# One plain fp32 product of attention weights by values for every graph, and the last graph's store on ScalarE's queue

## The chip, the cores and the metric

The kernel runs on the 8 cores of one Trainium2 chip, each with 8 of the 64 graphs and no traffic between cores. A time is the device time of the slowest core for one execution, in microseconds (us). A core has five engines that run side by side, each with its own queue of instructions, executed in the order written: TensorE (matmul, "PE" in the profile, its weight loads "PEld"), VectorE (DVE), ScalarE (ACT), GpSimd (POOL) and SyncE (SP, which here only issues transfers). They wait for one another by semaphores.

## The reference

Each graph has 128 nodes with 256 features. There are two layers, each followed by a residual sum and a layer norm.

```python
# layer 0: a transition matrix per graph, three hops
alpha = A * exp(leaky_relu(sj + si + ab)); T = alpha / (rowsum(alpha) + 1e-12)
H = sum over k = 0..2 of (T^k X) @ Wk[k] + bk[k];  x = layernorm(x + relu(H))
# layer 1: attention weighted by adj
q = x @ Wq.T + bq; k = x @ Wk.T + bk; v = x @ Wv.T + bv
w = adj * exp(q @ k.T); w = w / rowsum(w)
x = layernorm(x + w @ v)
```

The change concerns the product `w @ v`, with 128 x 128 weights and 128 x 256 values for each graph.

## The kernel before

The 8 graphs of a core are worked on one by one or in pairs (p = 0 to 3, two graphs each). Everything lies on chip; the inputs come by transfers that SP issues at the start, and each finished graph is stored by one transfer.

Most products are made as **split products**: an operand is cast by ScalarE to a reduced format (the "high" part, suffix _hi), VectorE or GpSimd subtracts that from the original (the "low" part, _lo), and TensorE sums three matmuls, high x high, high x low and low x high (`split_product`, its matmuls are on L808). Some products are made **plain**: one fp32 matmul, which the profile shows as two records. Plain are the products of the set-up, those of the first graphs (z_ and u_x for p < 2 and g < 2) and the last product of graphs 6 and 7 (L1018).

The steps of a graph g by name: z_ and u_x, u, h_x, h (layer 0, on TensorE), y1_, stats1_, mean1, var1 (VectorE), rstd1_ (GpSimd, a power), x1_ (the normalized rows), x1_transposes, g_ (keys by the folded query-key matrix; last_g for the last pair, once for each half), vs (scores and values in one product, 386 columns), e_score_ (the exponential of the scores, ScalarE, L471), w (times adj, VectorE L614 or GpSimd L348), **o** (weights by values, L1010 to L1023), den_ (the sum of weights, VectorE L724), den_inv_, o_scale_, y2_ (the residual, L743), stats2_, mean2, var2, rstd2_ (GpSimd, L360), y_out_ (L774 on VectorE, L500 on ScalarE), and the store (L284).

For graphs 0 to 5, o is a split product: ScalarE casts the values (high_v, L482) and the weights (high_wt, L487), VectorE makes the low part of the values (low_v, L705), GpSimd that of the weights (low_wt, L353). The values have two more columns, a one and a zero, so the product's column 256 is the sum of the weights; v_hi and v_lo share their memory with zv_hi and zv_lo of layer 0. For graphs 6 and 7, o is a plain product of w_all and last_v, an fp32 copy that ScalarE makes (copy_last_v, L465), and the sum of the weights comes from a product of its own with a column of ones (den_mm, L1008).

The order of the steps on TensorE, ScalarE, VectorE and GpSimd is written out in one list for each engine (L1026, L504, L778 and L364); an engine that meets a step whose inputs aren't there waits, and all behind it waits too. TensorE runs six matmuls of ones at the start (WARM_UP) and two more (warm_up_later). SP issues the eight stores in the order of the graphs, each when its y_out is set, and then waits until all have landed.

## Time and profile before

| what | value |
|---|---|
| runs shown | 66.58, 66.88, 67.02 us; median 66.88 |
| the profiled execution | 67.05 us, span of its slowest core 65.0 us |
| spans of the 8 cores | 63.8 to 65.0 us |
| busy TensorE, weight loads | 56.3 us (87% of the span), 50.8 us (78%) |
| busy VectorE, ScalarE, GpSimd | 46.6 us (72%), 38.1 us (59%), 24.1 us (37%) |

The span goes from the first to the last instruction of a core, and the profile shows the slowest core. Times in its rows are microseconds from the start of the span. An instruction's row has a start and a duration; for a stream of matmuls, the difference of two starts tells what one costs, since a matmul's own duration overlaps the next one's.

### The profile page before, as it was taken

How to read it: one execution, taken by the hardware profiler on the slowest of the kernel's cores; microseconds unless marked ns; L12 is line 12 of the kernel's file. 1: busy time of each engine (PE TensorE's matmuls, PEld its weight loads, DVE VectorE, ACT ScalarE, POOL GpSimd, SP SyncE). 2: the span in 40 equal slices, each digit the busy share in tenths (PEclk: the TensorE clock that was granted, in tenths of full speed). 3: DMA queues.
4: the chain of work that ended last, by engine and by line, in shares of the span. 5: the costliest groups of instructions: out<-in, count | busy, mean ns of one | idle time of the engine just before them, and what ended most of it. 6: DMA issues, size and time to landing. Idle time of an engine off the chain costs nothing.

```text
span 65.0 us, 1258 instructions; the slowest of 8 cores (63.8 to 65.0 us)
## 1 busy us (share of the span) xinstructions
PE 56.3 (87%) x375; PEld 50.8 (78%) x375; DVE 46.6 (72%) x195; ACT 38.1 (59%) x108; POOL 24.1 (37%) x44
## 2 busy tenths in 40 slices
PE   4999985999999999999999999999999998964000
PEld 1369873889899999999999998999997997931000
DVE  2011239077285898998976996999998799999950
ACT  5200293928895578899499755870389691472400
POOL 6000040611500022604000866993358578305640
PEclk9999999999999999999999999999999999999755
DMA  0879889999998000000000000000002200002253
GB/s 0 168 106 250 226 245 284 342 311 323 272 313 310 24 10 5 5 0 0 0 0 10 0 0 0 0 0 0 0 0 81 86 5 5 0 0 81 86 186 131
DMA packets 5328, 6.28 MB, mean 97 GB/s; under 512 B 679, under 2 KB 3914, under 8 KB 5322
## 3 DMA queue, kind: packets, MB, share of 16 engines
q1 hardware_dynamic: 5322, 6.20, 32.2%
q8 instruction: 3, 0.05, 0.3%
q14 instruction: 3, 0.02, 0.1%
HBM read 5.15 MB, written 1.05 MB: 95 GB/s over the span
## 4 chain that ended last, share of the span: by engine, by line
PE 44%; DVE 26%; DMA 10%; issue 6%; SPq 5%; POOL 4%; POOLq 1%; DVEq 0%
PE layer L808 25%; DMA xt_in<-in_xt 10%; PE vo_banks L808 4%; DVE stats L750 4%; PE layer L886 3%; PE vo_banks L866 3%; DVE y L648 2%; DVE gv_lo L689 2%; DVE y L743 2%; PE xg_bank L808 2%; DVE zv_lo L705 2%; POOL rstd L360 2%; SPq L239 2%; SPq L258 2%; PE xg_bank L968 1%
## 5 line engine op out<-in xcount | busy, mean ns | idle before, releaser
L808 PE MATMUL layer<-w_hi,xt_hi 128*128 128x256 f32 (+1 forms) x36 | 10.6, 296 | 0.0
L808 PE MATMUL layer<-w_lo,xt_hi 128*128 128x256 f32 (+1 forms) x36 | 10.2, 283 | 0.0
L808 PE MATMUL layer<-w_hi,xt_lo 128*128 128x256 f32 (+1 forms) x36 | 10.2, 283 | 0.0
L808 PEld LDWEIGHTS layer<-w_hi,xt_hi 128*128 128x128 f32 x36 | 6.8, 189 | 0.2
L360 POOL TENSOR_TENSOR rstd<-var_eps,minus_half 128x1 f32<-128x1 f32 x8 | 4.5, 576 | 6.5 <-DVE var_eps L760 6.5
L808 PEld LDWEIGHTS layer<-w_hi,xt_lo 128*128 128x128 f32 x36 | 6.8, 189 | 0.0
L808 PEld LDWEIGHTS layer<-w_lo,xt_hi 128*128 128x128 f32 x36 | 6.8, 189 | 0.0
L341 POOL TENSOR_TENSOR rstd<-var_eps,minus_half 128x2 f32<-128x2 f32 x4 | 2.8, 704 | 10.8 <-DVE var_eps L663 10.8
L336 POOL TENSOR_TENSOR x_in<-x,bv_all 128x256 f32<-128x256 f32 x8 | 5.8, 742 | 0.0
L886 PE MATMUL layer<-w_raw,xt_in 128*128 128x258 f32 x16 | 4.1, 390 | 1.1 <-DMA xt_in<-in_xt 1.1
L450 ACT ACTIVATE gv_hi<-xg_bank,u_col 128x256 fp32r<-128x256 f32 x6 | 2.5, 476 | 4.0 <-PE xg_bank L808 4.0
L823 PE MATMUL layer<-ones_bf 128*128 128x512 bf16 x8 | 3.6, 631 | 0.9 <-DVE ones_bf L518 0.9
L886 PEld LDWEIGHTS layer<-w_raw,xt_in 128*128 128x128 f32 x16 | 2.8, 190 | 1.6 <-issue 1.4
L808 PE MATMUL xg_bank<-x1t_hi,m_hi 128*128 128x256 f32 x14 | 4.1, 291 | 0.0
L348 POOL TENSOR_TENSOR w_all<-adjt_in,e_score 128x128 f32<-128x128 f32 x4 | 1.8, 460 | 6.0 <-ACT e_score L471 6.0
L648 DVE SCALAR_TENSOR_TENSOR y<-layer,x_in 128x256 f32<-128x256 f32 x8 | 3.3, 416 | 1.0 <-PE layer L808 0.9
L428 ACT CAST u_hi<-layer 128x256 fp32r<-128x256 f32 x8 | 2.9, 373 | 1.8 <-PE layer L808 1.8
L640 DVE TENSOR_TENSOR u_lo<-layer,u_hi 128x256 fp32r<-128x256 f32 x8 | 3.2, 413 | 1.1 <-ACT u_hi L428 1.1
L808 PE MATMUL xg_bank<-x1t_hi,m_lo 128*128 128x256 f32 x14 | 3.9, 280 | 0.0
L808 PE MATMUL xg_bank<-x1t_lo,m_hi 128*128 128x256 f32 x14 | 3.9, 280 | 0.0
L320 POOL TENSOR_TENSOR xt_lo<-xt_in,xt_hi 128x512 fp32r<-128x512 f32 x2 | 2.6, 1280 | 3.5 <-ACT xt_hi L394 3.5
L399 ACT CAST zv_hi<-layer 128x256 fp32r<-128x256 f32 x8 | 2.8, 376 | 1.7 <-DVE s_cols L591 1.7
(175 smaller groups left out, 189.1 us busy)
## 6 DMA issues: line engine op xcount, KB each, us to landing
x_in<-in_x SPq DMA_DIRECT2D x4, 256.0 KB, 7.6
out<-y SPq DMA_DIRECT2D x8, 128.0 KB, 1.7
wk_raw<-in_Wk SPq DMA_DIRECT2D x3, 256.0 KB, 7.2
xt_in<-in_xt SPq DMA_DIRECT2D x3, 256.0 KB, 7.6
adj_in<-in_adj SPq DMA_DIRECT2D x4, 128.0 KB, 7.1
adjt_in<-in_adjt SPq DMA_DIRECT2D x4, 128.0 KB, 6.9
wv0t_raw<-in_Wv0t SPq DMA_DIRECT2D x1, 256.0 KB, 2.8
w_raw<-in_Wk SPq DMA_DIRECT2D x1, 256.0 KB, 4.3
```

Of the source, the lines that this page charges most:

```text
L320: nc.gpsimd.tensor_tensor(xt_lo[:, p], xt_in[:, p], xt_hi[:, p].bitcast(F32), ALU.subtract).then_inc(xt_lo_set[p], 1)
L336: nc.gpsimd.tensor_tensor(x_in[:, p, i], x1[:, p, i], bv_all[:], ALU.add).then_inc(x1_bv_set, 1)
L341: nc.gpsimd.tensor_tensor(rstd1[:, p], var_eps1[:, p], minus_half[:], ALU.pow).then_inc(rstd1_set, 1)
L360: nc.gpsimd.tensor_tensor(rstd2[:, p, i:i + 1], var_eps2[:, p, i:i + 1], minus_half[:, 0:1], ALU.pow).then_inc(rstd2_set, 1)
L399: nc.scalar.copy(zv_hi[:, p, i, 0:D], z_of(g)).then_inc(z_hi_set, 1)
L428: nc.scalar.copy(u_hi[:, p, i], u_of(g)).then_inc(u_hi_set, 1)
L640: nc.vector.tensor_tensor(u_lo[:, p, i], u_of(g), u_hi[:, p, i].bitcast(F32), ALU.subtract).then_inc(u_lo_set, 1)
L648: nc.vector.scalar_tensor_tensor(out=y[:, p, i], in0=h_of(g), scalar=0.0, in1=x_in[:, p, i], op0=ALU.max, op1=ALU.add).then_inc(y1_set, 1)
L750: nc.vector.bn_stats(stats2[:, p, i], y[:, p, i]).then_inc(stats2_set, 1)
L808: last = mm(to, s, m, start=start and n == 0, stop=stop and n == len(terms) - 1, skip_group_check=True)
L823: mm(layer0[:, LAYER0_BANKS - 1], ones_bf[:].to_broadcast([128, 128]), ones_bf[:].to_broadcast([128, BANK]), start=True, stop=True)
L886: last = mm(layer0_of(g)[:, 0:Z_COLS], xt_in[:, p, i, c], w2_raw[:, c], start=(c == 0), stop=(c == C - 1), skip_group_check=True)
```

## The change

- o is one plain fp32 matmul for every graph, of w_all and a new tensor v_full: 257 columns for graphs 0 to 5 (256 values and a one, which gives the sum of the weights), 256 for the last two.
- high_v and copy_last_v now write v_full in fp32. high_wt, low_wt and low_v are gone, and with them wt_hi, wt_lo and last_v.
- The store of graph 7 is issued from ScalarE's queue, which then waits for all stores, as SP does.
- The four lists of steps are written anew.

```diff
--- before.py
+++ after.py
@@ -98,7 +98,6 @@

         s_cols = sb("s_cols", [128, PAIRS, PG, 2])
         zv_hi, zv_lo = (sb(n, [128, PAIRS, PG, V_COLS], F32R) for n in ("zv_hi", "zv_lo"))
-        v_hi, v_lo = zv_hi, zv_lo
         leaky, alpha = (sb(n, [128, PAIRS, PG, N]) for n in ("leaky", "alpha"))
         row_sum, row_sum_eps, row_inv = (sb(n, [128, PAIRS, PG]) for n in ("row_sum", "row_sum_eps", "row_inv"))
         t_hi, t_lo = (sb(n, [128, PAIRS, PG, N], F32R) for n in ("t_hi", "t_lo"))
@@ -113,10 +112,9 @@


         x1t_hi, x1t_lo = (sb(n, [128, PAIRS, C, PG, N], F32R) for n in ("x1t_hi", "x1t_lo"))
-        last_v = sb("last_v", [128, PG, D])
+        v_full = sb("v_full", [128, PAIRS, PG, D + 1])
         gv_hi, gv_lo = (sb(n, [128, GV_RING, C, PG, VS_COLS], F32R) for n in ("gv_hi", "gv_lo"))
         e_score, w_all = (sb(n, [128, PAIRS, PG, N]) for n in ("e_score", "w_all"))
-        wt_hi, wt_lo = (sb(n, [128, PAIRS, PG, N], F32R) for n in ("wt_hi", "wt_lo"))
         e_c, den, den_inv, o_scale = (sb(n, [128, PAIRS, PG]) for n in ("e_c", "den", "den_inv", "o_scale"))
         stats2 = sb("stats2", [128, PAIRS, PG, 6])
         mean_var2 = sb("mean_var2", [128, PAIRS, PG, 2])
@@ -279,7 +277,7 @@
             for p in range(1, PAIRS):
                 load_adjt(p)

-            for g in range(GRAPHS):
+            for g in range(GRAPHS - 1):
                 sp.wait_ge(y_out_set[g], 1)
                 sp.dma_start(out[g // PG, :, g % PG], y[:, g // PG, g % PG]).then_inc(stored, 16)
             sp.wait_ge(stored, 16 * GRAPHS)
@@ -347,12 +345,6 @@
                 pool.wait_ge(e_score_set, g + 1)
                 nc.gpsimd.tensor_tensor(w_all[:, p, i], adjt_in[:, p, i], e_score[:, p, i], ALU.mult).then_inc(w_set[g], 1)

-            def low_wt(g):
-                p, i = g // PG, g % PG
-                pool.wait_ge(wt_hi_set, g + 1)
-                nc.gpsimd.tensor_tensor(wt_lo[:, p, i], w_all[:, p, i], wt_hi[:, p, i].bitcast(F32),
-                                        ALU.subtract).then_inc(wt_lo_set[g], 1)
-
             def rstd2_(g):

                 p, i = g // PG, g % PG
@@ -361,10 +353,10 @@
                                         ALU.pow).then_inc(rstd2_set, 1)


-            low_first_x(1); low_x(1); low_w(0); rstd1_(0); low_x(3); rstd1_(1); w(1); x1_bv_(0); x1_bv_(1)
-            x1_bv_(2); rstd1_(2); low_wt(0); low_wt(1); x1_bv_(3); x1_bv_(4); x1_bv_(5); low_v_weights(1)
-            rstd2_(0); rstd1_(3); rstd2_(1); w(3); low_wt(2); low_wt(3); w(4); w(5); low_wt(4); low_wt(5)
-            x1_bv_(6); rstd2_(2); x1_bv_(7); rstd2_(3); rstd2_(4); rstd2_(5); rstd2_(6); rstd2_(7)
+            low_first_x(1); low_x(1); low_w(0); rstd1_(0); low_x(3); rstd1_(1); w(1); rstd1_(2); x1_bv_(0)
+            x1_bv_(1); x1_bv_(2); x1_bv_(3); x1_bv_(4); low_v_weights(1); rstd2_(0); rstd1_(3); w(3)
+            x1_bv_(5); x1_bv_(6); x1_bv_(7); w(4); w(5); rstd2_(1); rstd2_(2); rstd2_(3); rstd2_(4)
+            rstd2_(5); rstd2_(6); rstd2_(7)

         @block.scalar
         def _(act):
@@ -462,7 +454,7 @@

                 i = g % PG
                 act.wait_ge(vs_mm, g + 1)
-                nc.scalar.copy(last_v[:, i], values_of(g, 0, D)).then_inc(v_hi_set, 1)
+                nc.scalar.copy(v_full[:, g // PG, i, 0:D], values_of(g, 0, D)).then_inc(v_hi_set, 1)

             def e_score_(g):

@@ -479,12 +471,7 @@
             def high_v(g):
                 p, i = g // PG, g % PG
                 act.wait_ge(vs_mm, g + 1)
-                nc.scalar.copy(v_hi[:, p, i, 0:D], values_of(g, 0, D)).then_inc(v_hi_set, 1)
-
-            def high_wt(g):
-                p, i = g // PG, g % PG
-                wait_for(act, w_set, g)
-                nc.scalar.copy(wt_hi[:, p, i], w_all[:, p, i]).then_inc(wt_hi_set, 1)
+                nc.scalar.copy(v_full[:, p, i, 0:D], values_of(g, 0, D)).then_inc(v_hi_set, 1)

             def x1_(g):

@@ -501,26 +488,28 @@
                                      scale=rstd2[:, p, i:i + 1]).then_inc(y_out_set[g], 1)


-            high_first_x(0); high_z(0); high_first_x(1); high_w(2); high_w(1); high_z(1); high_x(1)
-            leaky_(0); e(0); high_z(2); high_z(3); t_rows_(0); high_w(0); high_t(0); leaky_(1); e(1)
-            high_u(0); high_u(1); high_x(2); h_bias(0); h_bias(1); t_rows_(1); high_t(1); high_m()
-            high_u(2); high_u(3); h_bias(2); h_bias(3); high_v_weights(0); high_x(3); high_x1t(0); leaky_(2)
-            e(2); high_v_weights(1); high_z(4); high_z(5); high_z(6); t_rows_(2); high_g(0); high_t(2)
-            x1_(3); high_u(4); high_u(5); leaky_(3); h_bias(4); h_bias(5); e(3); high_x1t(1); high_z(7)
-            e_score_(0); e_score_(1); t_rows_(3); high_wt(0); high_wt(1); high_v(0); high_v(1); high_t(3)
-            high_g(1); high_u(6); x1_(5); high_u(7); h_bias(6); h_bias(7); high_x1t(2); high_g(2); y_out_(0)
-            e_score_(2); high_wt(2); e_score_(3); high_v(2); high_v(3); high_v(4); high_x1t(3); high_wt(3)
-            e_score_(4); e_score_(5); high_v(5); high_wt(4); high_wt(5); high_last_g(0); high_last_g(1)
-            e_score_(6); copy_last_v(6); copy_last_v(7); e_score_(7); y_out_(2); y_out_(3); y_out_(4)
+            high_w(2); high_first_x(0); high_z(0); high_z(1); leaky_(0); e(0); high_x(1); high_first_x(1)
+            t_rows_(0); high_w(1); high_w(0); high_z(2); high_z(3); high_t(0); leaky_(1); e(1); high_u(0)
+            high_u(1); high_m(); h_bias(0); high_x(2); t_rows_(1); h_bias(1); high_t(1); high_v_weights(0)
+            high_u(2); high_u(3); h_bias(2); h_bias(3); high_x(3); high_z(4); high_z(5); high_x1t(0)
+            leaky_(2); e(2); t_rows_(2); high_z(6); high_z(7); high_t(2); high_g(0); x1_(3); leaky_(3)
+            high_u(4); high_u(5); e(3); e_score_(0); h_bias(4); h_bias(5); high_x1t(1); t_rows_(3)
+            e_score_(1); high_v_weights(1); high_t(3); high_g(1); high_v(0); x1_(5); high_v(1); high_u(6)
+            high_u(7); h_bias(6); h_bias(7); high_x1t(2); high_g(2); e_score_(2); e_score_(3); high_v(2)
+            high_v(3); high_x1t(3); y_out_(0); e_score_(4); e_score_(5); high_v(4); high_v(5)
+            high_last_g(0); high_last_g(1); e_score_(6); copy_last_v(6); e_score_(7); copy_last_v(7)
+            y_out_(2); y_out_(3); y_out_(4)
+
+            act.wait_ge(y_out_set[GRAPHS - 1], 1)
+            nc.scalar.dma_start(out[PAIRS - 1, :, PG - 1], y[:, PAIRS - 1, PG - 1]).then_inc(stored, 16)
+            act.wait_ge(stored, 16 * GRAPHS)

         @block.vector
         def _(dve):
             nc.vector.memset(ones_bf[:], 1.0).then_inc(ones_set, 1)
             nc.vector.memset(v_raw[:, :, V_COLS - 1:V_COLS], 0.0)

-            nc.vector.memset(v_hi[:, :, :, D:D + 1].bitcast(F32), 1.0)
-            nc.vector.memset(v_hi[:, :, :, D + 1:D + 2].bitcast(F32), 0.0)
-            nc.vector.memset(v_lo[:, :, :, D:D + 2].bitcast(F32), 0.0)
+            nc.vector.memset(v_full[:, :, :, D:D + 1], 1.0)
             nc.vector.memset(ones_r[:].bitcast(F32), 1.0).then_inc(ones_set, 1)

             def score_columns():
@@ -698,19 +687,6 @@
                     out=gv_lo[:, q, c, :, 0:N], in0=last_g_of(c), scalar=u_col[:, c:c + 1],
                     in1=gv_hi[:, q, c, :, 0:N].bitcast(F32), op0=ALU.add, op1=ALU.subtract).then_inc(g_lo_set, 1)

-            def low_v(g):
-                p, i = g // PG, g % PG
-                dve.wait_ge(v_hi_set, g + 1)
-                dve.wait_ge(e_c_set, g + 1)
-                nc.vector.tensor_tensor(v_lo[:, p, i, 0:D], values_of(g, 0, D), v_hi[:, p, i, 0:D].bitcast(F32),
-                                        ALU.subtract).then_inc(v_lo_set, 1)
-
-            def low_wt(g):
-                p, i = g // PG, g % PG
-                dve.wait_ge(wt_hi_set, g + 1)
-                nc.vector.tensor_tensor(wt_lo[:, p, i], w_all[:, p, i], wt_hi[:, p, i].bitcast(F32),
-                                        ALU.subtract).then_inc(wt_lo_set[g], 1)
-
             def den_(g):

                 p, i = g // PG, g % PG
@@ -775,27 +751,26 @@
                                         ALU.subtract, ALU.mult).then_inc(y_out_set[g], 1)


-            score_columns(); score_constants(); s_columns(0); low_z(0); s_columns(1); low_first_x(0)
-            low_w(2); low_w(1); s_columns(2); s_columns(3); low_z(1); alpha_(0); row_sum_eps_(0)
-            row_inv_(0); low_z(2); low_z(3); split_biases(); low_t(0); low_u(0); low_u(1); alpha_(1)
-            row_sum_eps_(1); row_inv_(1); low_x(2); y1_(0); low_t(1); stats1_(0); y1_(1); stats1_(1)
-            mean1(0); low_u(2); mean1(1); var1(0); low_u(3); attention_columns(); s_columns(4); s_columns(5)
-            x1_(0); x1_(1); y1_(2); low_m(); stats1_(2); low_x1t(0); mean1(2); y1_(3); alpha_(2)
-            s_columns(6); row_sum_eps_(2); row_inv_(2); stats1_(3); mean1(3); var1(1); low_z(4); low_z(5)
-            x1_(2); s_columns(7); low_z(6); shift1(3); low_t(2); low_g(0); low_v_weights(0); low_u(4)
-            low_u(5); alpha_(3); low_x1t(1); row_sum_eps_(3); low_z(7); row_inv_(3); w(0); y1_(4)
-            stats1_(4); mean1(4); y1_(5); stats1_(5); low_v(0); low_v(1); mean1(5); var1(2); low_t(3)
-            x1_(4); shift1(5); low_g(1); low_u(6); den_(0); low_u(7); den_inv_(0); den_(1); den_inv_(1)
-            o_scale_(0); o_scale_(1); y2_(0); y2_(1); low_x1t(2); stats2_(0); y1_(6); stats1_(6); y1_(7)
-            mean2(0); var2(0); stats1_(7); mean1(6); mean1(7); stats2_(1); var1(3); shift2(0); mean2(1)
-            low_g(2); w(2); var2(1); x1_(6); x1_(7); low_v(2); low_v(3); y_out_(1); den_(2); low_x1t(3)
-            den_inv_(2); o_scale_(2); y2_(2); low_v(4); stats2_(2); low_v(5); mean2(2); low_last_g(0)
-            den_(3); low_last_g(1); var2(2); den_(4); den_(5); den_inv_(3); den_inv_(4); den_inv_(5)
-            o_scale_(3); o_scale_(4); o_scale_(5); y2_(3); y2_(4); y2_(5); w(6); stats2_(3); shift2(2)
-            den_(6); stats2_(4); den_inv_(6); mean2(3); mean2(4); o_scale_(6); w(7); var2(3); var2(4)
-            stats2_(5); den_(7); y2_(6); den_inv_(7); mean2(5); shift2(3); o_scale_(7); stats2_(6)
-            shift2(4); var2(5); y2_(7); mean2(6); stats2_(7); var2(6); y_out_(5); mean2(7); var2(7)
-            y_out_(6); y_out_(7)
+            score_columns(); score_constants(); s_columns(0); s_columns(1); low_z(0); low_z(1); low_w(2)
+            alpha_(0); row_sum_eps_(0); row_inv_(0); low_first_x(0); low_w(1); s_columns(2); s_columns(3)
+            low_z(2); low_z(3); low_t(0); split_biases(); low_u(0); alpha_(1); row_sum_eps_(1); low_u(1)
+            row_inv_(1); attention_columns(); low_m(); low_x(2); low_t(1); y1_(0); stats1_(0); y1_(1)
+            low_u(2); stats1_(1); mean1(0); mean1(1); var1(0); low_u(3); s_columns(4); s_columns(5); x1_(0)
+            x1_(1); y1_(2); stats1_(2); low_z(4); low_z(5); y1_(3); low_x1t(0); alpha_(2); s_columns(6)
+            row_sum_eps_(2); row_inv_(2); stats1_(3); mean1(2); mean1(3); s_columns(7); var1(1); x1_(2)
+            low_t(2); shift1(3); low_g(0); low_v_weights(0); low_u(4); low_u(5); low_z(6); low_z(7)
+            alpha_(3); row_sum_eps_(3); row_inv_(3); w(0); low_x1t(1); y1_(4); stats1_(4); y1_(5)
+            stats1_(5); mean1(4); mean1(5); var1(2); low_t(3); shift1(5); x1_(4); low_g(1); low_u(6)
+            low_u(7); den_(0); den_(1); den_inv_(0); o_scale_(0); y2_(0); stats2_(0); low_x1t(2); mean2(0)
+            var2(0); den_inv_(1); y1_(6); y1_(7); stats1_(6); mean1(6); stats1_(7); o_scale_(1); y2_(1)
+            mean1(7); shift2(0); var1(3); low_g(2); x1_(6); x1_(7); stats2_(1); w(2); mean2(1); den_(2)
+            low_x1t(3); den_(3); den_inv_(2); den_inv_(3); o_scale_(2); o_scale_(3); y2_(2); y2_(3)
+            stats2_(2); stats2_(3); mean2(2); var2(1); var2(2); mean2(3); low_last_g(0); low_last_g(1)
+            den_(4); y_out_(1); den_inv_(4); den_(5); var2(3); o_scale_(4); den_inv_(5); shift2(2)
+            o_scale_(5); y2_(4); y2_(5); w(6); stats2_(4); stats2_(5); mean2(4); w(7); var2(4); mean2(5)
+            shift2(3); den_(6); den_(7); den_inv_(6); var2(5); den_inv_(7); o_scale_(6); o_scale_(7)
+            shift2(4); y2_(6); y2_(7); stats2_(6); stats2_(7); mean2(6); var2(6); y_out_(5); mean2(7)
+            var2(7); y_out_(6); y_out_(7)

         @block.tensor
         def _(pe):
@@ -1010,27 +985,23 @@
             def o(g):

                 p, i = g // PG, g % PG
-                if g >= LAST:
-                    pe.wait_ge(w_set[g], 1)
-                    pe.wait_ge(v_hi_set, g + 1)
-                    pe.wait_ge(e_score_set, g + 1)
-                    pe.wait_ge(e_c_set, g + 1)
-                    mm(vo_of(g)[:, 0:D], w_all[:, p, i], last_v[:, i], start=True, stop=True).then_inc(o_mm, 1)
-                    return
-                wait_for(pe, wt_lo_set, g)
-                pe.wait_ge(v_lo_set, g + 1)
-                split_product(vo_of(g)[:, 0:V_COLS], [(wt_hi[:, p, i], wt_lo[:, p, i])],
-                              [(v_hi[:, p, i], v_lo[:, p, i])], True, True).then_inc(o_mm, 1)
-
-
-            warm_up_later(); score_weights(); score_bias(); z_(0); c_product(); z_(1); u_x(0); spread_s(0)
+                columns = D if g >= LAST else D + 1
+                pe.wait_ge(w_set[g], 1)
+                pe.wait_ge(v_hi_set, g + 1)
+                pe.wait_ge(e_score_set, g + 1)
+                pe.wait_ge(e_c_set, g + 1)
+                mm(vo_of(g)[:, 0:columns], w_all[:, p, i], v_full[:, p, i, 0:columns], start=True,
+                   stop=True).then_inc(o_mm, 1)
+
+
+            score_weights(); c_product(); score_bias(); z_(0); z_(1); warm_up_later(); spread_s(0); u_x(0)
             z_(2); z_(3); m_products(); t_transposes(0); spread_s(1); u_x(1); u(0); u(1); u_x(2)
             bias_product(); u_x(3); h_x(0); h(0); t_transposes(1); h_x(1); h(1); u(2); u(3); z_(4); z_(5)
-            h_x(2); h(2); spread_s(2); x1_transposes(0); h_x(3); h(3); z_(6); g_(0); z_(7); t_transposes(2)
+            h_x(2); h(2); h_x(3); x1_transposes(0); spread_s(2); h(3); z_(6); z_(7); g_(0); t_transposes(2)
             u_x(4); u_x(5); u(4); u(5); spread_s(3); x1_transposes(1); vs(0); vs(1); h_x(4); h(4); h_x(5)
-            h(5); t_transposes(3); g_(1); u_x(6); u(6); u_x(7); u(7); o(0); o(1); x1_transposes(2); h_x(6)
-            h(6); h_x(7); h(7); g_(2); vs(2); vs(3); vs(4); x1_transposes(3); o(2); vs(5); last_g(0)
-            last_g(1); o(3); o(4); o(5); vs(6); vs(7); den_mm(6); o(6); den_mm(7); o(7)
+            h(5); g_(1); t_transposes(3); u_x(6); u_x(7); u(6); u(7); o(0); o(1); x1_transposes(2); h_x(6)
+            h(6); h_x(7); h(7); g_(2); vs(2); vs(3); vs(4); x1_transposes(3); o(2); o(3); vs(5); last_g(0)
+            last_g(1); o(4); o(5); vs(6); vs(7); den_mm(6); o(6); den_mm(7); o(7)


 def kernel(**inputs):
```

## Rows read from the trace of the kernel before

**Rows 1.** Windows: stretch, length, busy us (instructions) of each engine, clock, DMA share, GB/s.

```profile
17.00:36.50 19.50, 19.50 (x155) 19.19 (x155) 15.97 (x63) 15.52 (x45) 3.46 (x6) 1.00 0.21 69
36.50:53.34 16.84, 16.78 (x126) 16.01 (x126) 15.30 (x56) 10.98 (x36) 11.42 (x20) 1.00 0.05 17
53.34:57.00 3.66, 3.48 (x25) 3.27 (x23) 3.66 (x20) 1.21 (x5) 2.35 (x4) 1.00 0.01 2
57.00:62.90 5.90, 1.55 (x7) 0.74 (x6) 5.32 (x29) 2.36 (x6) 2.77 (x5) 0.84 0.26 89
```

**Rows 2.** Timeline of TensorE, plain and split products: start, duration, line, operands, count.

```profile
11.31 1.98 PE L886 MATMUL layer<-w_raw,xt_in 128*128 128x258 f32 x8 [0.73 <-DMA xt_in<-in_xt]
13.13 1.91 PE L866 MATMUL vo_banks<-wk_raw,wq_raw 128*128 128x258 f32 x8
14.88 0.28 PE L871 MATMUL vo_banks<-wk_raw 128*128 128x1 f32 x2
...
41.45 0.28 PE L808 MATMUL vo_banks<-zv_hi,wt_hi 128*128 128x258 f32 x1
...
42.17 0.60 PE L968 MATMUL xg_bank<-ident,x 128*128 128x128 f32 x4
```

**Rows 3.** Chain of waits: start, length, what.

```profile
49.70 0.43 POOL wt_lo L353
...
62.42 0.41 DVE y L774
```

**Rows 4.** Timeline of TensorE around its waits.

```profile
39.62 0.28 PE L808 MATMUL layer<-w_hi,xt_lo 128*128 128x256 f32 x1
39.90 0.39 PE L808 MATMUL layer<-zv_hi,t_hi 128*128 128x256 f32 x1
...
42.63 0.39 PE L808 MATMUL layer<-w_hi,xt_hi 128*128 128x256 f32 x1
...
49.51 0.60 PE L968 MATMUL sp_bank<-ident,x 128*128 128x128 f32 x4
50.17 0.39 PE L808 MATMUL vo_banks<-zv_hi,wt_hi 128*128 128x258 f32 x1
...
53.18 0.28 PE L808 MATMUL vo_banks<-zv_hi,wt_hi 128*128 128x258 f32 x1
...
54.61 0.41 PE L808 MATMUL layer<-gv_hi,x1t_hi 128*128 128x386 f32 x1 [0.18 <-DVE gv_lo L697]
```

**Rows 5.** Groups by line and form: busy us, mean ns, idle time before.

```profile
L353 POOL TENSOR_TENSOR wt_lo<-w_all,wt_hi 128x128 fp32r<-128x128 f32 x6 | 2.7, 468 | 1.0 <-ACT wt_hi L487 0.9
L487 ACT CAST wt_hi<-w_all 128x128 fp32r<-128x128 f32 x6 | 1.7, 300 | 0.3 <-DVE w_all L614 0.3
L705 DVE TENSOR_TENSOR zv_lo<-vo_banks,zv_hi 128x256 fp32r<-128x256 f32 x4 | 1.5, 415 | 0.2 <-ACT zv_hi L482 0.2
```

**Rows 6.** Timelines of ScalarE and VectorE, from the last pair's keys on.

```profile
53.39 0.47 ACT L458 ACTIVATE gv_hi<-sp_bank,u_col 128x256 fp32r<-128x256 f32 x1
57.00 0.37 ACT L465 COPY last_v<-layer 128x256 f32<-128x256 f32 x1 [0.37 <-PE layer L808]
57.27 0.28 ACT L471 ACTIVATE e_score<-layer 128x128 f32<-128x128 f32 x1
...
53.99 0.47 DVE L697 SCALAR_TENSOR_TENSOR gv_lo<-sp_bank,u_col,gv_hi 128x256 fp32r<-128x256 f32 x1
...
57.91 0.28 DVE L614 TENSOR_TENSOR w_all<-adjt_in,e_score 128x128 f32<-128x128 f32 x1
...
58.74 0.16 DVE L724 TENSOR_TENSOR den<-sp_bank,e_c 128x1 f32<-128x1 f32 x1
```

**Rows 7.** Timeline of SP's queue at the end, and the stores' time to landing.

```profile
62.34 0.33 SPq L284 DMA_DIRECT2D out<-y  x1
62.86 0.33 SPq L284 DMA_DIRECT2D out<-y  x1
...
DMA to landing us min/median/max: 1.7/1.7/2.9
```

## The prediction

> **What bounds the kernel now.** I read the windows first. From 17.00 to 53.34 us the row of TensorE is full: 19.50 of 19.50 us and then 16.78 of 16.84 us [rows 1]. TensorE starts that run on a transfer (z_(2) at 11.31 us waits for xt_in), so nothing done earlier moves its start [rows 2]. VectorE is the second full engine: 15.30 of 16.84 us in the same stretch, all 3.66 us from 53.34 to 57.00 us, and 5.32 of 5.90 us after that, where TensorE has 1.55 us [rows 1]. The chain of waits names VectorE lines from 36.5 us on, with ScalarE and GpSimd steps between, such as wt_lo at 49.70 us [rows 3]; but TensorE has next to no idle time beside that chain, so the chain shows a tie. I therefore price the middle by what TensorE must execute plus its visible waits, and the end by the way from vs_(6) over the last softmax weights to the last y_out on VectorE (62.42 us plus 0.41) [rows 3] and its store.
>
> **What is removed.** Six casts wt_hi of 300 ns on ScalarE, six differences wt_lo of 468 ns on GpSimd and six differences of the values on VectorE, 415 ns each for the four of this shape (the other two differ only in the bank) [rows 5]. That is 1.8, 2.8 and 2.5 us, by start-to-start times somewhat less. None of it is TensorE's. While TensorE is full it is worth only the waits that it causes there; at the end VectorE's part counts in full.
>
> **One product.** Two split products take 42.17 - 41.45 = 0.72 us, 0.36 each. For a plain fp32 product I take the eight records of 258 columns, (14.88 - 13.13) / 8 = 0.219 us, two records to a product: 0.44 us [rows 2]. So the plain product is 0.08 us longer, 0.48 us for six. The Trainium skill ("FP8 and Floating Point Precision", TensorE Precision Notes) counts true fp32 as four passes through the array, which against the three of the split would be 0.36 x 4 / 3 = 0.48 us and an estimate of +0.72 us for the six. The row says +0.48 us, and the sum goes by the row; by the rule the term of the middle below would be 0.12 us larger.
>
> **Start, to 36.5 us.** All four orders change here, but TensorE's instructions are the same ones, and z_(2) still waits for its transfer. warm_up_later now fills the hole ahead of it (0.73 us of idle time) [rows 2]. What can come is a new wait: h_x(1) has t_rows_(1) and h_bias(1) close ahead of it, z_(7) has y1_(3). Lower end 0 (there is hardly an idle moment to win), upper end +0.3 us, the length of the largest wait TensorE has now (39.62 to 39.90 us, less one natural spacing of 0.12, with 0.1 us more until the following matmul) [rows 4]. I take +0.1 us.
>
> **Middle, 36.5 us to the last matmul of last_g(1)** (next start 53.18 us) [rows 4].
> - Products: o(0) to o(2) are 3 x 0.08 = +0.24 us. o(3) moves from behind last_g to ahead of vs(5): +0.44 us whole. Changing from plain back to split matmuls costs some 0.1 us wherever it occurs, as the slower first spacing at 39.90 or 42.63 us hints, but the transposes stand there already, so its number here is the same. Sum +0.68 us.
> - Waits gone: u(6) waits for t_lo(3) at 39.90 us. The new order puts u_x(6) and u_x(7) ahead of it, and t_transposes(3) behind g_(1), so VectorE has 1.4 us for it: -0.26 us. x1_transposes(3) to o(2) takes 50.17 - 49.51 = 0.66 us, the same four transposes earlier take 42.63 - 42.17 = 0.46 us [rows 2, 4]; the rest is the wait for wt_lo(2) [rows 3], which is no longer made: -0.2 us.
> - A wait that can come: ScalarE now runs x1_(5) and high_v(1) ahead of high_u(6), and h_x(6) needs u_lo(6) and its bias. o(0), o(1) and x1_transposes(2) cover it with about 1.3 us. 0 to +0.3 us, I take +0.1 us.
>
> Together +0.3 us: last_g(1) is issued by 53.5 us. Next in line for o(2) to o(5) are w on GpSimd and the plain copy of the values on ScalarE. w(4) and w(5) now stand behind three x1_bv_; their products stand behind last_g, so that should stay covered. If not, TensorE stands still where it would anyhow wait for gv_lo.
>
> **From last_g(1) to vs(6).** Today 54.61 - 53.18 = 1.43 us: cast on ScalarE at 53.39 us, VectorE's difference at 53.99 us although the cast ended at 53.86 us [rows 4, 6]. Only that 0.13 us can go, as o(4) and o(5) (0.88 us plus 0.1 us of change) fit into the time. -0.1 us.
>
> **From vs(6) to den(7).** Today 58.74 - 54.61 = 4.13 us. ScalarE copies last_v(7) from 57.00 us and only then makes e_score(7) at 57.27 us; w(7) waits for VectorE's queue until 57.91 us and ends at 58.19 us; den(7) follows 0.55 us later [rows 4, 6]. After: e_score(7) comes ahead of the copy, so it starts 2.39 us behind vs(6) and ends at 2.67; w(7) 0.04 + 0.28 us; den(7) 0.55 us: 3.54 us. VectorE must be free then: y2_(3), stats2_(3) and the small work of graph 3 now come ahead of low_last_g, which the freed 2.5 us allow. -0.6 us; bounds 0 (VectorE's queue still late) and -0.7.
>
> **From den(7) to the end.** The same work in another order: y2, statistics, two powers in a row on GpSimd, y_out. 0 +- 0.15 us.
>
> **The store.** SP's issue for graph 6 is over at 62.34 + 0.33 = 62.67 us, and that of graph 7 begins at 62.86 us, 0.03 us behind the end of y_out [rows 3, 7]. SP is free, so a second issuer saves nothing. No row shows a store from ScalarE. Lower end 0. Upper end: as late as the slowest store landed, 2.9 instead of 1.7 us [rows 7], +1.2 us. I take 0, as the other stores land after about 1.7 us. Behind ScalarE's new wait stands nothing but its wait for all stores; y_out_(4) is ahead of it.
>
> **Sum.** +0.1 + 0.3 - 0.1 - 0.6 + 0 + 0 = -0.3 us. The profiled execution took 67.05 us (span 65.0 us and 2.05 us around it), 0.17 us above the median of 66.88 us. 67.05 - 0.3 is 66.75 us, and against the median 66.6 us.
>
> **The rivals.**
> 1. VectorE, not TensorE, sets the middle (the chain speaks for it, the full row of TensorE against it). Then neither the start nor the middle gets longer, since TensorE's extra time hides behind VectorE's lost 2.5 us, and the end loses the 0.6 us and another 0.3 us of backlog behind den(7): 0.1 + 0.3 us of costs fall away, and -0.1 - 0.6 - 0.3 = -1.0 us stand: 65.9 us.
> 2. Slower: TensorE's queue decides and the end gives nothing back. The place is o(2) and o(3), ahead of vs(5) and last_g: +0.68 us in the middle without either wait recovered, -0.1 us up to vs(6), 0 for the end because w(7) still stands behind VectorE's statistics: +0.58 + 0.1 = +0.7 us, 67.6 us. It decides when VectorE starts w(7) more than 0.6 us after e_score(7) is done. For it: w(7) stands late in the new order too, behind stats2_(4) and stats2_(5). Against it: the freed VectorE time lies just ahead.
> 3. The last store lands late from the new queue: -0.3 + 1.2 = +0.9 us, 67.8 us. Against it: the median store of before lands in 1.7 us [rows 7].
> 4. The half of the change that moves the store does nothing, which is already the forecast's assumption and costs it nothing.
>
> **How the numbers follow.** Forecast 0.52, rival 1 0.26, rival 2 0.15, rival 3 0.07. About 1% is what can be told from no change here, so the limits are 66.21 and 67.55 us. The forecast's own range is 66.1 to 67.0 us (the bounds of its waits), a tenth of it faster by over 1%. Faster: 0.05 + 0.25 = 0.30. Slower: half of rival 2 and nearly all of rival 3, 0.13. Within 1%: 0.57. The range 65.8 to 67.5 us takes in rival 1 and most of rival 2 and leaves out about 0.2.
>
> **What would show it.** Plain products at 0.22 us a record; last_g(1)'s last matmul some 0.3 us later and vs(6) some 0.2 us later than now; den(7) 0.4 us earlier and 3.5 us after vs(6); SP idle, and ScalarE's issue right behind the last y_out with a landing of 1.7 us. It is wrong if TensorE shows new gaps ahead of h_x(1), z_(7) or h_x(6), if w(7) starts well after e_score(7), or if vs(6) comes earlier than now.

## The result, and the profile after

The changed kernel takes 67.59 us (median of 5 runs, 67.32 to 67.80), the kernel before 66.85 us beside it (5 runs, 66.55 to 67.02): 1.0101 times as long, 95% interval 1.0062 to 1.0140. That is 1 us over the forecast and above the range. All ratios here are against the kernel before on the same chip and leave out disturbed executions, above all those over 1.5% above the fastest of their kernel.

The profiled execution took 67.32 us, the shortest of the five; in the other four the slowest core needs 65.6 to 66.0 us. Its cores differ more than those before (63.8 to 65.0 us):

```profile
core 0: 64.3 us, clock 0.968
...
core 4: 65.5 us, clock 0.965
...
core 6: 65.1 us, clock 0.985
```

Six cores need 64.0 to 64.6 us, two need 65.1 and 65.5 us, and the slowest sets the time. So the first thing to compare is a late core with an early one. TensorE's timeline from the start, core 4:

```profile
0.93 2.74 PE L798 MATMUL layer<-ones_bf 128*128 128x512 bf16 x6 [0.93 <-DVE ones_bf L509]
3.76 2.08 PE L815 MATMUL sp_bank<-cols,wv0t_raw 128*128 128x128 f32 x8
5.63 0.85 PE L830 MATMUL vo_banks<-cols 128*128 128x1 f32 x4
6.34 1.20 PE L823 MATMUL xg_bank<-cols 128*128 128x128 f32 x4
7.34 3.09 PE L861 MATMUL layer<-w_raw,xt_in 128*128 128x258 f32 x8
10.26 0.59 PE L798 MATMUL layer<-ones_bf 128*128 128x512 bf16 x2
10.77 0.40 PE L879 MATMUL sp_bank<-ident,s_cols 128*128 128x128 f32 x2
11.01 1.13 PE L896 MATMUL layer<-wk_raw,xt_in 128*128 128x256 f32 x4
11.98 0.82 PE L861 MATMUL layer<-w_raw,xt_in 128*128 128x258 f32 x3
```

The same view of core 0:

```profile
0.93 2.74 PE L798 MATMUL layer<-ones_bf 128*128 128x512 bf16 x6 [0.93 <-DVE ones_bf L509]
3.81 1.95 PE L815 MATMUL sp_bank<-cols,wv0t_raw 128*128 128x128 f32 x8
5.60 0.50 PE L830 MATMUL vo_banks<-cols 128*128 128x1 f32 x4
5.96 0.69 PE L823 MATMUL xg_bank<-cols 128*128 128x128 f32 x4
7.22 1.98 PE L861 MATMUL layer<-w_raw,xt_in 128*128 128x258 f32 x8 [0.56 <-DMA xt_in<-in_xt]
9.04 0.59 PE L798 MATMUL layer<-ones_bf 128*128 128x512 bf16 x2
...
10.75 1.69 PE L861 MATMUL layer<-w_raw,xt_in 128*128 128x258 f32 x7
```

Read the starts. c_product (L830) takes 0.71 us on core 4 and 0.36 us on core 0, twice as long; z_(0) and z_(1) (L861, the row of eight) take 2.92 us to the next start on core 4 and 1.82 us on core 0. On core 4 TensorE still runs at the lower of its two levels (1.2 instead of 2.4 GHz), after the same six matmuls of ones and the same score_weights; core 0 is at the upper one. Core 4's row at 11.98, z_(2), names no transfer: it starts when TensorE's own queue gets to it. Before, that start was 11.31 us and a transfer set it [rows 2]. Core 6, the other late one, also has a hole ahead of score_weights, which waits for the transfer of cols:

```profile
4.19 2.07 PE L815 MATMUL sp_bank<-cols,wv0t_raw 128*128 128x128 f32 x8 [0.52 <-DMA cols<-in_columns]
```

The clock columns don't show the level: core 6 has a higher mean than most, and the windows (stretch, length, busy us of each engine, granted clock, DMA share, GB/s) read 1.00 for this stretch on core 4, and for the same work on core 0:

```profile
7.30:9.70 2.40, 2.40 (x8) 1.93 (x7) 0.44 (x3) 1.16 (x4) 0.00 (x0) 1.00 0.84 238
...
7.20:9.04 1.84, 1.82 (x9) 1.52 (x10) 0.16 (x1) 1.43 (x4) 0.00 (x0) 1.00 1.01 254
```

The level is read from the spacing of rows.

Most of the rest came nearly as forecast. Core 4, the products and their neighbours on TensorE:

```profile
42.05 1.03 PE L993 MATMUL vo_banks<-v_full,w_all 128*128 128x257 f32 x4
42.91 0.60 PE L943 MATMUL xg_bank<-ident,x 128*128 128x128 f32 x4
43.49 0.39 PE L783 MATMUL layer<-w_hi,xt_hi 128*128 128x256 f32 x1
...
50.40 0.60 PE L943 MATMUL sp_bank<-ident,x 128*128 128x128 f32 x4
50.84 1.03 PE L993 MATMUL vo_banks<-v_full,w_all 128*128 128x257 f32 x4
...
54.19 1.03 PE L993 MATMUL layer<-v_full,w_all 128*128 128x257 f32 x4
55.62 0.41 PE L783 MATMUL layer<-gv_hi,x1t_hi 128*128 128x386 f32 x1 [0.40 <-DVE gv_lo L686]
```

From 36.50 us to the last but one of these rows TensorE's row is full, as before [rows 1]:

```profile
36.50:54.19 17.69, 17.69 (x131) 16.99 (x130) 15.20 (x56) 10.57 (x34) 10.54 (x16) 1.00 0.03 8
```

Two plain products take 42.91 - 42.05 = 0.86 us; o(2) follows its transposes after 0.44 us; the last row is vs(6). Then the end, on ScalarE (e_score(7), the store) and VectorE (w(7), den(7), the last two y_out), with SP's last issue between:

```profile
58.01 0.28 ACT L463 ACTIVATE e_score<-layer 128x128 f32<-128x128 f32 x1 [0.36 <-PE layer L783]
58.39 0.29 DVE L603 TENSOR_TENSOR w_all<-adjt_in,e_score 128x128 f32<-128x128 f32 x1
59.23 0.16 DVE L700 TENSOR_TENSOR den<-sp_bank,e_c 128x1 f32<-128x1 f32 x1 [0.23 <-PE sp_bank L983]
62.42 0.93 DVE L750 TENSOR_SCALAR y<-y,mean_var,rstd 128x256 f32<-128x256 f32 x2 [0.16 <-POOL rstd L352]
62.86 0.33 SPq L282 DMA_DIRECT2D out<-y  x1
63.39 0.37 ACTq L504 DMA_DIRECT2D out<-y  x1
```

The slowest cores before and after, step by step:

| stretch | before | after | difference | forecast |
|---|---|---|---|---|
| start of z_(2) | 11.31 | 11.98 | +0.67 | 0 |
| z_(2) to what follows last_g(1) | 41.87 | 42.21 | +0.34 | +0.4 (its +0.1 from the start term) |
| from there to vs(6) | 1.43 | 1.43 | 0 | -0.1 |
| vs(6) to den(7) | 4.13 | 3.61 | -0.52 | -0.6 |
| den(7) to the end of y_out | 4.09 | 4.12 | +0.03 | 0 |
| end of y_out to the end of the span | 2.15 | 2.15 | 0 | 0 |

The sum is +0.52 us, the difference of the spans (65.5 and 65.0 us).

### The profile page after: what moved, and what is told of

The parts are those of the page before. It is cut to its first block, busy times and chain, and to the rows that moved or that the text cites. A ratio compares the mean times of both kernels' runs of the same rounds, so it can differ in the third digit from the quotient of the medians.

```text
span 65.5 us, 1227 instructions; the slowest of 8 cores (64.0 to 65.5 us)
## 1 busy us (share of the span) xinstructions
PE 58.1 (89%) x369; PEld 51.7 (79%) x369; DVE 45.7 (70%) x187; ACT 36.3 (55%) x102; POOL 21.9 (33%) x38
## 4 chain that ended last, share of the span: by engine, by line
PE 73%; DVE 14%; DMA 4%; issue 2%; POOL 1%; ACT 1%; POOLq 1%; SPq 1%; DVEq 0%
PE layer L783 31%; PE layer L861 7%; PE vo_banks L783 7%; PE xg_bank L783 6%; DMA cols<-in_columns 4%; PE sp_bank L815 3%; DVE y L719 3%; DVE stats L726 3%; PE layer L896 3%; PE vo_banks L841 3%; PE xg_bank L943 2%; PE xg_bank L823 2%; PE vo_banks L993 1%; PE vo_banks L846 1%; DVE gv_lo L686 1%
## 5 line engine op out<-in xcount | busy, mean ns | idle before, releaser
L861 PE MATMUL layer<-w_raw,xt_in 128*128 128x258 f32 x16 | 5.0, 468 | 0.0
L299 POOL TENSOR_TENSOR xt_lo<-xt_in,xt_hi 128x256 fp32r<-128x256 f32 x1 | 1.0, 968 | 11.7 <-ACT xt_hi L366 11.7
L861 PEld LDWEIGHTS layer<-w_raw,xt_in 128*128 128x128 f32 x16 | 3.9, 252 | 0.7
L410 ACT ACTIVATE alpha<-alpha,row_inv 128x128 f32<-128x128 f32 x8 | 2.8, 395 | 1.3 <-DVE row_inv L612 1.3
```

Of the source, the lines that this page charges most:

```text
L410: last = nc.scalar.activation(alpha[:, p, g], alpha[:, p, g], ACT.Copy, scale=row_inv[:, p, g:g + 1])
L861: last = mm(layer0_of(g)[:, 0:Z_COLS], xt_in[:, p, i, c], w2_raw[:, c], start=(c == 0), stop=(c == C - 1), skip_group_check=True)
```

## The experiments

**Theory 1:** with two warm-up matmuls fewer ahead of score_weights, the clock rises late on some cores, and that costs the time. **Rivals:** the new lists or the store from ScalarE's queue cost it. The lines in the diffs are the start of TensorE's list unless said otherwise.

**The warm-ups back in front.**

```diff
-score_weights(); c_product(); score_bias(); z_(0); z_(1); warm_up_later(); spread_s(0); u_x(0)
+warm_up_later(); score_weights(); c_product(); score_bias(); z_(0); z_(1); spread_s(0); u_x(0)
```

> The changed kernel with its two later warm-up matmuls put back ahead of score_weights, all else as changed. Theory 1 (clock): the loss is z_(0) and z_(1) at the lower clock level on those cores where TensorE was short of work at about 3.7 us. With eight warm-ups in one run z_(0) and z_(1) take about 2 us of 8 records on every core (0.22 us a record, not 0.36), z_(2) starts at 11.0 to 11.4 us, and the kernel comes out 0.2 to 0.5 us faster than before, ratio 0.993 to 0.997. Theory 2 (plain product): the longer products in the middle are the loss; then nothing but the start moves and the ratio stays at 1.005 to 1.010. Theory 3 (other order at the start: c_product ahead of score_bias, u_x(0) behind spread_s(0), ScalarE's and VectorE's lists): z_(2) stays late, at 11.7 us or later, ratio about 1.01.

66.74 us, ratio 0.9934 (0.9915 to 0.9954). Core 4, TensorE:

```profile
0.93 3.59 PE L798 MATMUL layer<-ones_bf 128*128 128x512 bf16 x8 [0.93 <-DVE ones_bf L509]
4.32 1.66 PE L815 MATMUL sp_bank<-cols,wv0t_raw 128*128 128x128 f32 x8
5.81 0.50 PE L830 MATMUL vo_banks<-cols 128*128 128x1 f32 x4
...
10.96 0.82 PE L861 MATMUL layer<-w_raw,xt_in 128*128 128x258 f32 x3
```

c_product's row is 0.50 us long, as on the early core above (0.85 us on the late one), and z_(2) starts 1.02 us earlier than in the changed kernel. On cores 2 and 5 c_product still runs at the lower level (0.72 and 0.69 us to the next start), but no core does so in z_(0) and z_(1). This one move takes the ratio from 1.0101 to 0.9934.

**The same move, in the kernel before.**

```diff
-warm_up_later(); score_weights(); score_bias(); z_(0); c_product(); z_(1); u_x(0); spread_s(0)
+score_weights(); score_bias(); z_(0); c_product(); z_(1); warm_up_later(); u_x(0); spread_s(0)
```

> The kernel before with only its two later warm-up matmuls moved behind z_(1), where the change puts them; products, lists and stores as before. Theory 1 (clock): some of the eight cores run z_(0) and z_(1) at about 0.36 us a record and start z_(2) 0.5 to 0.9 us late; since the slowest core counts, ratio 1.008 to 1.013. Theory 2 (plain product) and theory 3 (other order at the start): nothing changes beyond 0.1 us, ratio 0.998 to 1.002.

Ratio 1.0031 (1.0006 to 1.0055): the direction is right, the size is short. One core of the profile is late (z_(2) at 11.87 us), where the changed kernel had two. The ratio rests on six of twelve executions; in the other six single cores need 66 to 68 us, and more late ones may be among them. By this ratio six matmuls in front are not the whole cause.

**The mended kernel with its last store on SP again** (the start of the first experiment kept):

```diff
-            for g in range(GRAPHS - 1):
+            for g in range(GRAPHS):
...
-            act.wait_ge(y_out_set[GRAPHS - 1], 1)
-            nc.scalar.dma_start(out[PAIRS - 1, :, PG - 1], y[:, PAIRS - 1, PG - 1]).then_inc(stored, 16)
-            act.wait_ge(stored, 16 * GRAPHS)
```

> The kernel with the warm-ups first and the last store issued by SP again, so that only the product and the lists differ from before. If a store from ScalarE's queue costs or gains nothing (as the prediction took it), this is within 0.1 us of the kernel with the warm-ups first. If its own queue costs something at the end (up to 1.2 us by the bound), this is that much faster, and the time from the last y_out's end to the end of the span falls below 2.15 us.

0.9937 (0.9914 to 0.9961) beside 0.9934: the store's queue is worth nothing that can be told.

**The plain product alone:** the kernel before with the changed o and v_full, its lists with only high_wt, low_wt and low_v struck out, its start and its store kept. Of ScalarE's list, as an example:

```diff
-            e_score_(2); high_wt(2); e_score_(3); high_v(2); high_v(3); high_v(4); high_x1t(3); high_wt(3)
+            e_score_(2); e_score_(3); high_v(2); high_v(3); high_v(4); high_x1t(3)
```

> The kernel before with the plain product and the removed casts and differences, but with the old lists (the steps that are gone simply struck out), the old warm-ups and the last store on SP. It tells what the product is worth without the new lists. By the prediction's terms: o(0) to o(5) cost 6 x 0.08 = 0.5 us on TensorE, the waits ahead of u(6) stays and that ahead of o(2) goes (0.2 us), the differences of the values no longer hold VectorE (2.5 us). If TensorE sets the middle: vs_(6) starts 0.1 to 0.3 us later than 54.61 us and the end is 0 to 0.3 us earlier: ratio 0.995 to 1.000. If VectorE sets the middle: vs_(6) starts earlier and the ratio is 0.985 to 0.993. If the product itself is the loss: 1.003 to 1.008.

0.9938 (0.9915 to 0.9962), as good as the mended kernel. The new lists bring nothing that can be told beyond the plain product. The expectation missed: the ratio lies between its two ranges, and the way there is another one than under the new lists. From z_(2) to vs(6) this kernel takes 42.8 to 43.0 us on six of its eight cores (43.2 and 43.3 us on two), the kernel before 43.2 to 43.7 us, the changed one 43.6 to 43.8 us on seven of eight. So under the old lists the middle got some 0.45 us shorter although TensorE's products are longer: the wait ahead of u(6) went without a new order, that ahead of o(2) too, and vs(6) no longer waits for gv_lo. From vs(6) to the end of y_out it then takes 8.49 us, before 8.23 us, in the changed kernel 7.73 us. The new lists move the gain from the middle to the end, and the sum is about the same.

The next four ran on another chip. **The changed kernel again:**

> The changed kernel as it is, beside the kernels below on one chip. Theory 1 (clock): in the profile one or more of the eight cores runs z_(0) and z_(1) at 0.3 to 0.4 us a record, starts z_(2) 0.4 us or more after the others and is the slowest; ratio 1.005 to 1.014 again. If the first comparison was an accident of its chip: ratio below 1.000 and no such core.

1.0104 (1.0046 to 1.0162), three cores late in the profile.

**Seven in front, one later,** in the changed kernel:

```diff
-WARM_UP, WARM_UP_LATER = 6, 2
+WARM_UP, WARM_UP_LATER = 7, 1
```

> The changed kernel with seven warm-ups ahead of score_weights and one behind z_(1), instead of six and two. Theory 1 (clock): the one matmul of 0.43 us helps in part: late cores are rarer than with six, ratio between that of the changed kernel and the 0.993 of the one with eight first, about 1.000. If it is the hole of 0.1 us between the sixth warm-up and score_weights that counts, not the amount of work, the seventh closes it and the ratio is 0.993 like with eight.

Two kinds of execution: three of 66.50 to 66.57 us, and four of 67.62 to 67.91 us in which one to three cores need 65.8 us or more. The ratio, 0.9961 (0.9914 to 1.0008), is of the first kind alone, so it says nothing of the late ones. The expectation's own number, about 1.000, is not tested by it. Late cores are rarer (6 of 56 spans are 65.1 us or longer, against 26 of 72 in the changed kernel's two series), but still there, all of them at 65.8 us or more.

**Ten in front, none later,** with the list of the first experiment:

```diff
-WARM_UP, WARM_UP_LATER = 6, 2
+WARM_UP, WARM_UP_LATER = 6, 4
```

> Ten warm-ups ahead of score_weights (they end at about 5.2 us), none behind z_(1). Theory 1 (clock): every core is at the higher level when z_(0) comes, but score_weights starts 0.8 us later; as z_(2) has about 0.4 us of slack on its way, the start loses up to 0.4 us: ratio 0.993 to 0.999. If eight still left some cores late, ten is the better one: ratio below 0.992.

0.9966 (0.9947 to 0.9985), all six executions within 66.65 to 66.76 us, no core late (0 of 48). Its slowest core, TensorE:

```profile
0.93 4.45 PE L798 MATMUL layer<-ones_bf 128*128 128x512 bf16 x10 [0.93 <-DVE ones_bf L509]
5.17 1.85 PE L815 MATMUL sp_bank<-cols,wv0t_raw 128*128 128x128 f32 x8
```

score_weights starts 0.85 us later than with eight, and no gain over eight can be told.

**A better end?** The plain product under the old lists, with two steps moved up: e_score_(7) ahead of copy_last_v(7) on ScalarE, w(7) ahead of den_(6) and stats2_(4) on VectorE.

```diff
-e_score_(6); copy_last_v(6); copy_last_v(7); e_score_(7)
+e_score_(6); copy_last_v(6); e_score_(7); copy_last_v(7)
...
-den_(6); stats2_(4); den_inv_(6); mean2(3); mean2(4); o_scale_(6); w(7); var2(3); var2(4)
-stats2_(5); den_(7); y2_(6); den_inv_(7); mean2(5); shift2(3); o_scale_(7); stats2_(6)
-shift2(4); var2(5); y2_(7); mean2(6); stats2_(7); var2(6); y_out_(5); mean2(7); var2(7)
+w(7); den_(6); stats2_(4); den_inv_(6); mean2(3); mean2(4); o_scale_(6); var2(3); var2(4); den_(7)
+y2_(6); den_inv_(7); stats2_(5); o_scale_(7); mean2(5); shift2(3); y2_(7); var2(5); stats2_(6)
+shift2(4); mean2(6); stats2_(7); var2(6); y_out_(5); mean2(7); var2(7)
```

> The plain product with the old lists, and only the tail in the order of the change: e_score_(7) ahead of copy_last_v(7), w(7) ahead of den_(6) and stats2_(4). If TensorE's wait for w(7) sets the end, den_(7) comes 0.5 us earlier and the kernel gains as much again: ratio 0.985 to 0.988. If VectorE is simply full to the end, the moved work comes back behind den_(7) and the ratio stays at 0.992 to 0.995.

66.32 us, 0.9903 (0.9865 to 0.9942), between the two ranges expected: it beats both kernels. Whether it beats the plain product alone, which ran on another chip, is asked below.

**Why did the kernel before lose less by the late warm-ups?** In the kernel before, c_product stands behind z_(0), in the changed one ahead of score_bias. The last four runs share a third chip. **The kernel before with the changed start:**

```diff
-warm_up_later(); score_weights(); score_bias(); z_(0); c_product(); z_(1); u_x(0); spread_s(0)
+score_weights(); c_product(); score_bias(); z_(0); z_(1); warm_up_later(); u_x(0); spread_s(0)
```

> The kernel before, with TensorE's list beginning as in the changed kernel: score_weights, c_product, score_bias, z_(0), z_(1), warm_up_later. The version with only warm_up_later moved measured 1.003 and not the 1.008 to 1.013 forecast. Theory 1 (only the two warm-ups missing ahead of score_weights count): 1.001 to 1.005 as there. Rival (c_product ahead of score_bias and z_(0) makes the late clock more frequent, so it is a second cause): 1.008 to 1.015, and at least two cores in the profile with z_(0) and z_(1) at some 3 us together instead of 2.

1.0143 (1.0095 to 1.0191), three late cores. The latest, TensorE:

```profile
6.23 0.85 PE L855 MATMUL vo_banks<-cols 128*128 128x1 f32 x4
...
7.94 3.06 PE L886 MATMUL layer<-w_raw,xt_in 128*128 128x258 f32 x8
...
12.35 0.82 PE L886 MATMUL layer<-w_raw,xt_in 128*128 128x258 f32 x3
```

**The changed kernel with c_product alone put back behind z_(0):**

```diff
-score_weights(); c_product(); score_bias(); z_(0); z_(1); warm_up_later(); spread_s(0); u_x(0)
+score_weights(); score_bias(); z_(0); c_product(); z_(1); warm_up_later(); spread_s(0); u_x(0)
```

> The changed kernel with c_product alone put back behind z_(0); warm_up_later stays behind z_(1). Theory 1: as the changed kernel, 1.008 to 1.014. Rival (c_product's place is a second cause): between, 0.996 to 1.004, with at most one core late in the profile.

1.0036 (1.0002 to 1.0070), one late core:

```profile
7.11 1.93 PE L861 MATMUL layer<-w_raw,xt_in 128*128 128x258 f32 x4
8.83 0.80 PE L830 MATMUL vo_banks<-cols 128*128 128x1 f32 x4
9.49 1.12 PE L861 MATMUL layer<-w_raw,xt_in 128*128 128x258 f32 x4
...
12.16 0.38 PE L861 MATMUL layer<-w_raw,xt_in 128*128 128x258 f32 x1
```

Theory 1 falls as the only cause. With six in front, the old place of c_product gives 1.0031 and 1.0036 in the two kernels, the new one 1.0143 and 1.0101 or 1.0104. In the changed kernel alone the intervals still overlap; the two runs on this chip have 4 of 80 spans of 65.4 us or longer with the old place (this run) and 9 of 32 with the new one. Both kernels point the same way, so I take c_product's place as the second cause; by what it acts no run shows. With eight in front it does no harm that can be told, as the first experiment shows.

**The old lists again, and with the new end again:**

> Plain product under the old lists, again, beside the next one on one chip: 0.992 to 0.996 as measured.

> The same with the last scores' exponential and w(7) moved up. If that move is worth what the two chips showed, 0.003 below the run ahead of it: 0.988 to 0.992. If VectorE, full to the end, gives it all back: the same as the run ahead of it within 0.002.

0.9937 (0.9905 to 0.9969) and 0.9893 (0.9853 to 0.9932). The difference is there again, this time on one chip, but the intervals overlap, and the profiles don't bear it out. The slowest core of each, first without and then with the new end: vs(6), w(7), den(7) and the last two y_out, for the first also z_(2).

```profile
10.88 1.98 PE L861 MATMUL layer<-w_raw,xt_in 128*128 128x258 f32 x8
...
53.71 0.42 PE L783 MATMUL layer<-gv_hi,x1t_hi 128*128 128x386 f32 x1
57.28 0.28 DVE L601 TENSOR_TENSOR w_all<-adjt_in,e_score 128x128 f32<-128x128 f32 x1
58.11 0.16 DVE L699 TENSOR_TENSOR den<-sp_bank,e_c 128x1 f32<-128x1 f32 x1
61.27 0.93 DVE L749 TENSOR_SCALAR y<-y,mean_var,rstd 128x256 f32<-128x256 f32 x2 [0.16 <-POOL rstd L353]
```

```profile
53.92 0.42 PE L783 MATMUL layer<-gv_hi,x1t_hi 128*128 128x386 f32 x1
56.69 0.29 DVE L601 TENSOR_TENSOR w_all<-adjt_in,e_score 128x128 f32<-128x128 f32 x1
58.01 0.15 DVE L699 TENSOR_TENSOR den<-sp_bank,e_c 128x1 f32<-128x1 f32 x1
61.44 0.93 DVE L749 TENSOR_SCALAR y<-y,mean_var,rstd 128x256 f32<-128x256 f32 x2 [0.16 <-POOL rstd L353]
```

Behind vs(6), w(7) comes 0.80 us earlier (2.77 instead of 3.57 us), den(7) only 0.31 us, and the end of y_out 0.04 us (8.45 instead of 8.49 us): VectorE has the same work to finish and is hardly idle (busy 4.53 of the 4.92 us from w(7) on, and 5.20 of 5.68 us). The new end's worth stays open. The first fence also shows the shorter middle of the old lists: 53.71 - 10.88 = 42.83 us.

## Why the prediction was wrong

**The step that failed** is the start: "TensorE's instructions are the same ones, and z_(2) still waits for its transfer. warm_up_later now fills the hole ahead of it". The term was +0.1 us (0 to +0.3), and "nothing done earlier moves its start". On the slowest core that start moved by +0.67 us, because what stands ahead of z_(2) ran longer: z_(0) and z_(1) 1.1 us longer than on core 0 (rows of 3.09 and 1.98 us), at the lower clock, and then 0.51 us of warm_up_later. The rows of core 4 before showed 0.73 us of idle time ahead of z_(2); that much was covered, and no more. Fewer matmuls of ones in front set this off, and by all that the runs show c_product ahead of z_(0) adds to it; I had given neither a price nor a rival. The sentence also took one core's row for all eight. Before, z_(2) waits for its transfer on four cores (0.82, 0.27, 0.73 and 0.23 us on cores 0, 1, 4 and 5), and TensorE's queue sets its start on the others; in the changed kernel it waits for the transfer on core 2 alone. On the early cores that did no harm: on core 0 z_(2) starts at 10.75 us, 10.98 us before.

The other steps, one by one:

- **One product,** 0.44 us: measured 0.43 us. The Trainium skill ("FP8 and Floating Point Precision", TensorE Precision Notes) counts four passes; the estimate of 0.48 us, which took each pass as a third of a split product, is above this trace too. By that estimate the middle's term would grow by 0.16 us and not by the 0.12 us stated, as o(3) comes in whole.
- **The middle:** both waits went (u(6)'s; o(2) after 0.44 instead of 0.66 us [rows 4]). The possible wait came: h_x(6) is 0.58 us behind its transposes, 0.12 us more than before, forecast +0.1. In all +0.34 us from z_(2) on, against +0.4 with the start's +0.1, which was waits ahead of h_x(1) and z_(7) of 0.1 us each. The row of TensorE is full, as forecast.
- **last_g(1) to vs(6),** -0.1 us: nothing. vs(6) still waits 0.40 us for gv_lo behind o(5). VectorE's second difference again starts 0.13 us behind the end of its cast (55.00 and 54.87 us), the very time that was to go. A small step missed.
- **vs(6) to den(7),** -0.6 us: -0.52 us. e_score(7) starts 2.39 us behind vs(6) as forecast; w(7) 0.10 instead of 0.04 us behind its end.
- **The end and the store,** 0 and 0: +0.03 and 0 us. The Trainium skill ("DMA: Bandwidth & Descriptors", Issuing engines are not separate DMA queues) says that another issuing engine saves only the time of the issue. The trace agrees: an issue takes 0.37 us on ScalarE and 0.33 us on SP, from y_out to the end it is 2.15 us either way, and the ratios are 0.9934 and 0.9937.

**The rivals.** Rival 2's time, 67.6 us, is the time measured, but not by its way: it asked that w(7) start more than 0.6 us behind e_score(7), and the row shows 0.10 us. Rival 3's late landing did not come. Rival 1's 65.9 us did not come either: from z_(2) to what follows last_g(1) the mended kernel takes 42.26 us on its slowest core, the changed one 42.21 us, the kernel before 41.87 us; with the new lists the middle got longer. Under the old lists it got some 0.45 us shorter, but that needs no rival: the forecast's own terms for o(0) to o(2) (+0.24 us), the two waits (-0.26 and -0.2 us) and vs(6) (-0.1 us) give -0.3 us there, and the rest stays open. What made the changed kernel's middle longer is its new order, o(3) ahead of vs(5) above all. With the start mended the sum of the forecast's other terms stands: 0.9934 x 66.88 us is 66.4 us, within its own range of 66.1 to 67.0 us.

**Open:** why one core's clock is late and the next one's is not, with the same rows up to then; it changes from execution to execution. Part of it may be the hole ahead of score_weights: of the 40 cores in the five profiles with six in front, the six that waited longest for cols (0.49 to 0.72 us, score_weights from 4.16 to 4.39 us) are all late, of the other 34 four are, core 4 above among them. Eight matmuls of ones end at about 4.3 us, so they fill that hole too; no run here separates the hole from the number of matmuls. Also open is why, with six in front and the old place of c_product, the changed kernel (1.0036) is not ahead of the kernel before (1.0031); the runs are on two chips, and the intervals leave room for 0.5%.

## What to carry to other kernels

Work without a result at the start of a queue can be what brings the clock up: moving it, or changing what follows it, has a price, and where the slowest of eight cores counts it is enough that one core pays it. Read the first rows of every core, not of the slowest alone, and price a start that "waits for its transfer" by how much idle time that wait leaves. A measured time that equals a rival's proves nothing until the rival's own row is there.

## What the runs showed of the hardware

- The same first rows can leave a core at either clock level, for some 4 us more on core 4 of the changed kernel (from c_product into z_(1)): c_product at 0.09 or 0.18 us a matmul. The level shows in the spacing of rows only, not in the clock columns.
- How often that happens depends on what TensorE does first. Cores of the profiles with more than one record of z_(0) at the lower level: 8 of 24 with six matmuls of ones in front and c_product ahead of z_(0), 2 of 16 with six and c_product behind it, 1 of 8 with seven, none of 64 with eight or ten.
- The place of four matmuls of one column each (c_product, 0.36 us) came with 0.7% in the changed kernel (1.0104 and 1.0036) and 1.1% in the kernel before (1.0143 and 1.0031), each pair from two chips.
- A row of TensorE that reads as full can hide waits: 17.69 of 17.69 us busy in the changed kernel, with h_x(6) 0.12 us late in it; 16.78 of 16.84 us in the kernel before, with o(2) 0.2 us late.
